# Row transposes of a routed block moved next to those of z, and the last waits for landings moved from GpSimd to the sync engine

## What was changed

Three edits. In each routed block, TensorE does the row transposes of block b+1 right behind the z transposes of block b-1, so one chunk (3 matmuls) of the gate-and-up product now comes behind both and not between them. GpSimd no longer waits, at its end, for the last scatter-adds of the four output buffers, nor signals them as landed. The sync engine instead loads the counts of groups and of the half group, works out the number of blocks, waits for the four buffers' landings itself, and then adds to a semaphore of its own.

```diff
@@ sync engine, at its end
             sp.wait_ge(out_begun, 2 * 16)
-            sp.wait_ge(all_added, 1)
+            groups = sp.value_load(group_count[0:1, 0:1], min_val=1, max_val=GROUPS)
+            half = sp.value_load(half_count[0:1, 0:1], min_val=0, max_val=1)
+            blocks = groups * UNROLL + half * HALF_GROUP + HEAD
+            for buf in range(OUTS):
+                sp.wait_ge(rows_landed[buf], ((blocks + (OUTS - 1 - buf)) // OUTS + SHARED_TURNS) * 16)
+            sp.sem_inc(sp_tick, 1)
@@ TensorE, step of a routed block
                 gate_up(range(0, 1))
                 turn_z(b + (TILES - 1), 1 - par)
-                gate_up(range(1, 2))
                 turn_x(b + 1, (u + 1) % UNROLL, 1 - par, next_turn)
-                gate_up(range(2, DC - 1))
+                gate_up(range(1, DC - 1))
                 next_entry = pe.value_load(table[0:1, ENTRY, bass.ds(b + 1, 1)], min_val=1, max_val=E)
                 gate_up(range(DC - 1, DC)).then_inc(gu_done, 1)
@@ GpSimd, at its end
-            for buf in range(OUTS):
-                landed(end + half * HALF_GROUP, buf)
-            pool.sem_inc(all_added, 1)
```

More of the change, by code:

```diff
@@ L311, in build @@
         o_ready = sem("o_ready")
-        all_added = sem("all_added")
         def quarter(q):
```

## The computation

```
def ffn(hidden_states, gate_w, bias, Wg, Wu, Wd, Sg, Su, Sd):
    x = hidden_states.reshape(-1, 512)
    scores = sigmoid(x @ gate_w.T) + bias
    topk_w, topk_idx = top_k(scores, 4)
    topk_w = topk_w / (sum(topk_w, -1, keepdims=True) + 1e-20)
    cw = sum(one_hot(topk_idx, 16) * topk_w[..., None], axis=1)
    g = einsum('th,eih->eti', x, Wg)
    u = einsum('th,eih->eti', x, Wu)
    zw = silu(g) * u * cw.T[:, :, None]
    out = einsum('eti,ehi->th', zw, Wd)
    return out + silu(x @ Sg.T) * (x @ Su.T) @ Sd.T
result = x + ffn(cond(x, itok), ...)
```

## Baseline

| | before |
|---|---|
| median of 3 runs | 302.67 us |
| the profiled execution, its own time | 302.72 us |
| span in the profile | 300.9 us |
| granted TensorE clock, mean | 0.986 |
| TensorE busy | 278.8 us (93%) |
| VectorE busy | 159.8 us (53%) |
| ScalarE busy | 146.0 us (49%) |
| GpSimd busy | 109.1 us (36%) |
| idle before the z_lo subtraction L786, in all | 39.1 us |
| from the start of the last scatter-add to the end of the span | 300.9 - 291.59 = 9.3 us |

### One profiled run, no edit

The page is one execution under the profiler, slowest core; times in us unless marked ns, Lnnn a source line. Parts: engine busy times, 40 slices in busy tenths (PEclk is TensorE's granted clock), DMA queues, the critical chain, the costliest instruction groups (busy, mean ns, idle before and its releaser), DMA issues.

```text
span 300.9 us, 6038 instructions
## 1 busy us (share of the span) xinstructions
PE 278.8 (93%) x1422; PEld 219.5 (73%) x1423; DVE 159.8 (53%) x322; ACT 146.0 (49%) x298; POOL 109.1 (36%) x94
## 2 busy tenths in 40 slices
PE   6989999998989989899999999989999999999940
PEld 3967887776767667687888788778788788887720
DVE  0893653888787575825534633862656433332310
ACT  3716623323666575646536545854747343333420
POOL 0000000002108146544654565365564555544440
PEclk9999999999999999999999999999999999999995
DMA  7985112005796999999996696596475665646342
GB/s 234 409 342 209 70 39 104 1 2 70 170 329 189 332 280 290 301 258 239 269 314 127 111 319 115 108 288 136 82 132 84 131 105 114 110 100 109 46 61 35
DMA packets 17494, 50.88 MB, mean 169 GB/s; under 512 B 3536, under 2 KB 3536, under 8 KB 17424
## 3 DMA queue, kind: packets, MB, share of 16 engines
q0 software_dynamic: 9744, 22.61, 39.7%
q1 hardware_dynamic: 7136, 25.81, 23.6%
q10 hardware_dynamic: 576, 2.10, 1.8%
HBM read 35.75 MB, written 16.85 MB: 175 GB/s over the span
## 4 chain that ended last, share of the span: by engine, by line
PE 62%; DMA 13%; DVE 10%; issue 4%; ACT 4%; SPq 2%; DVEq 1%; POOL 1%; ACTq 0%; POOLq 0%
PE bank L920 18%; PE bank L922 18%; PE bank L921 17%; DMA raw<-weights 9%; PE bank L1008 5%; DMA wcond<-cond_w 3%; PE bank L985 2%; DVE w_lo L635 2%; PE bank L946 1%; DMA xg<-y_rows,row_i 1%; ACT w_hi L428 1%; DVE z_lo L786 1%; SPq L353 1%; SPq L350 1%; POOL out_rows L1207 1%
## 5 line engine op out<-in xcount | busy, mean ns | idle before, releaser
L1194 POOL DMA_INDIRECT out_rows<-o_sb,row_i x34 | 54.4, 1599 | 38.1 <-issue 17.8
L920 PE MATMUL bank<-w_hi,x_hi 128*128 (+1 forms) x152 | 66.6, 438 | 0.3 <-issue 0.2
L922 PE MATMUL bank<-w_hi,x_lo 128*128 (+1 forms) x152 | 60.0, 395 | 0.0
L921 PE MATMUL bank<-w_lo,x_hi 128*128 (+1 forms) x152 | 59.7, 392 | 0.0
L1177 POOL DMA_INDIRECT xg<-y_rows,row_i x39 | 40.4, 1035 | 50.4 <-DVE acond L801 37.4
L635 DVE TENSOR_TENSOR w_lo<-raw,w_hi (+1 forms) x72 | 45.5, 688 | 12.8 <-ACT w_hi L428 12.4
L428 ACT CAST w_hi<-raw (+1 forms) x72 | 39.9, 621 | 11.1 <-SPq L358 8.5
L465 ACT COPY o_sb<-bank 128x512 f32<-128x512 f32 x46 | 26.9, 585 | 35.9 <-PE bank L922 35.9
L920 PE MATMUL bank<-w_hi,z_hi 128*128 (+1 forms) x92 | 37.8, 411 | 6.3 <-DVE z_lo L786 6.3
L786 DVE TENSOR_TENSOR z_lo<-bank,z_hi 128x256 fp32r<-128x256 f32 x46 | 19.4, 422 | 39.1 <-ACT z_hi L455 37.8
L791 DVE TENSOR_TENSOR x_lo<-bank,x_hi 128x512 fp32r<-128x512 f32 x39 | 26.9, 689 | 23.4 <-ACT x_hi L459 23.3
(11 more groups left out here) (158 smaller groups left out, 380.0 us busy)
## 6 DMA issues: line engine op xcount, KB each, us to landing
raw<-weights SPq DMA_DIRECT2D x24, 768.0 KB, 7.2
y_rows<-y_sb SPq DMA_DIRECT2D x8, 256.0 KB, 2.0
out_rows<-o_sb POOLq DMA_DIRECT2D x8, 256.0 KB, 7.1
xT<-x_t ACTq DMA_DIRECT2D x3, 512.0 KB, 7.8
xg<-y_rows,row_i POOLq DMA_INDIRECT x39, 4.0
out_rows<-o_sb,row_i POOLq DMA_INDIRECT x34, 4.9
xT<-x_t SPq DMA_DIRECT2D x1, 512.0 KB, 7.4
wcond<-cond_w SPq DMA_DIRECT2D x1, 512.0 KB, 9.5
```

The source lines that it names most:

```text
L920: mm(acc, hi(c), wh(c), start=(c == 0), stop=False)
L921: mm(acc, hi(c), wl(c), start=False, stop=False)
L922: last = mm(acc, lo(c), wh(c), start=False, stop=(c == of - 1))
L1194: pool.indirect_dma_start(out=out, out_offset=bass.IndirectOffsetOnAxis(ap=row_i[:, b:b + 1], axis=0), in_=o_sb[:, b % OUTS], in_offset=No ...
```

## Measured

The kernel now needs 0.99% less time.

The changed kernel took 299.66 us, the median of 7 runs (298.99 to 305.31), against 302.95 us for the kernel before (7 runs, 301.98 to 304.01). (The 302.67 us further up are the median of the first three of these seven.) One execution, that of 305.31 us, was a slow one, and all ratios here are taken without slow ones. The ratio is 0.9901, with a 95% interval from 0.9878 to 0.9923: faster by 1.0%, about 3.0 us. The two medians are 3.3 us apart, which lies in that interval. The profiled execution took 299.38 us with a span of 297.6 us; before it was 302.72 us with a span of 300.9 us.

A forecast was written before the change was run, and what follows sets the result against it. TensorE was taken to set the pace in routed blocks, 4.8 us each without a gap. Switch 0, last block about 0.5 us and tail 0.3 us sum to -0.8 us: 302.67 to 301.9 us, range 300.4 to 303.1.

The forecast's parts named there:

- The switch: On TensorE in routed blocks, grouping saves nothing between transposes and matmuls: 0.11 us per transpose both ways, 0 us counted.
- Earlier rows pay only in the last block: x_hi and x_lo come 0.69 us earlier; only in the last block L801 and the scatter-add move up about 0.5 us.
- The tail: Of 9.3 us behind the last scatter-add, GpSimd's counting of four waits and one engine hop go: 0.3 us saved.
- queue steps and a hop: At the program's end, queue steps of 0.1 to 0.2 us and one hop between engines gave the 0.3 us estimate.
- The other side: Late gathers or ScalarE taking x_hi too early cost 38 blocks 0.1 us each: 306 us; slower by over 1%: 0.05.

## Review

### Why the prediction was wrong

The main cause of the measured 3.0 us (1.0%) is, by the traces, the new order on TensorE: with one group of transposes instead of two a routed block takes 4.76 us instead of 4.80 us, and with the end of the last blocks that makes 1.5 us. Next to it, the waits taken from GpSimd make 0.8 us. The prediction had -0.8 us, 301.9 us, with a range of 300.4 to 303.1; the measured 299.66 us lie below it.

**The switch was counted as zero. This is the step that failed.** The prediction took the four matmul starts around each group of transposes, got 0.11 us per transpose for two and for four, and concluded that leaving a group costs nothing. Close to the group that is nearly right. The mean distances of starts in undisturbed blocks give 0.665 us for 2 + 4 transposes apart (0.136 + 0.314 - 0.227 and 0.354 + 0.316 - 0.227) and 0.660 us for six together (0.217 + 0.354 + 0.316 - 0.227). The cost is spread over the matmuls behind it: the 18 matmul spacings that make up the rest of a block take 4.135 us in the kernel before and 4.10 us in the changed one, in the mean 0.2297 and 0.2278 us. Behind the four row transposes the next seven spacings are 0.228 to 0.234 us before and 0.225 to 0.232 us after; far from transposes they are 0.227 us in both. Rows of 0.01 us could not show that, and the prediction took 0.23 us for both. The block period, from the start of one pair of z transposes to the start of the next, shows it: 4.80 us before, 4.76 us after. The 29 periods from the eighth to the 36th, which hardly wait for weights, took 141.71 against 140.77 us; 0.89 of these 0.94 us lie in the 22 undisturbed ones. It held in every trace with either order: with two groups in the old places 141.71 and 141.82 us, with one group 140.77, 140.90, 140.73 and 140.72 us. That is 0.8 to 1.1 us for 29 blocks.

That the grouping does this, and not the earlier x_hi and x_lo, is shown by the run in which the row transposes stood first in a block, apart from z. ScalarE took x_hi directly behind z_hi as in the change, and the undisturbed period was 4.79 us. With three groups it was 4.81 us. A further group is a cost of 0.01 to 0.04 us in undisturbed blocks, where the trace shows no wait of TensorE. This is shown for the undisturbed block only: with the row transposes first the 29 periods took 140.89 us, as the blocks at loop edges got cheaper, by a cause that stays open. What inside TensorE widens the spacings stays open too.

**Earlier rows pay only in the last block: right, and a little too small.** The prediction moved VectorE's product that makes z (L801, now L805) up by 0.5 us. The last period went from 4.74 to 4.11 us, 0.63 us: L805 followed the silu by 0.15 us and not by 0.86, as x_lo and the value loads behind it came early enough. The prediction had left 0.3 us for that distance, as in the blocks before (0.21 to 0.41 us in most), but there too it was the value loads behind x_lo that made it long: in the changed kernel nearly all blocks have 0.15 us. It also carried the gain whole to the last scatter-add, and there 0.28 us went back: ScalarE copies out o_sb ahead of z_hi in both kernels. Before, it began that at 286.64 and took z_hi at 287.45, 0.47 us behind the start of the z transposes (286.98). Now the z transposes came earlier and the copy began only at 284.52, so z_hi was taken 0.77 us behind their start (285.00 - 284.23). The two periods ahead of the last gave 0.25 us more, which the prediction didn't have. The last but one of all periods is 5.26 to 5.29 us in the four traces with one group and 5.52 to 6.37 us in the four others.

**The tail was mis-sized: 0.3 us forecast, 0.8 us measured.** The prediction counted queue steps and a hop, and had nothing behind them at the end of the program. With the sync engine's waits alone the tail from the last scatter-add to the end was 8.35 us, with the order alone 9.4 us. With the whole change and GpSimd's waits put back, though nobody needed its signal, it was 9.3 us. What GpSimd does behind its last wait is a DRAIN in its queue, 4.1 us long in the kernel before (from 296.6 us on, with the span's end at 300.9). Without the wait it begins before the landing (at 288.9 us) and takes 8.5 us, to 297.4 us. That is still 3.2 us behind the end of the sync engine's waits at 294.2 us. So of the 4.1 us about 0.8 to 0.9 are now hidden behind the landing; why not more, the traces don't say.

**The other side didn't come.** No gather was late for transposes one chunk earlier: the idle time before L1012 is 0.0 us, and ScalarE's taking x_hi early didn't hold up z in the steady blocks.

Summed, the trace shows 0.94 + 0.25 + 0.63 - 0.28 = 1.54 us for the order and 0.83 us for the tail, together 2.4 us. The remaining 0.9 us between the two spans lie before period 8, where the blocks wait for weight transfers. The start of that period varied from 128.75 us to 132.8 us between runs with the same order: it is 129.68 us in the kernel before, 128.75 us in the changed one, and 130.09 us in a second trace of the changed one. A second timing of the changed kernel gave 0.9902, a gain of 3.0 us with 2.1 to 3.8 us inside its interval. So 2.4 us is shown, and whether another 0.6 us has a cause or is chance stays open. Timed alone the order gave 0.34% and the sync engine's waits 0.34%, both with intervals from about 0.7% to zero. So the times don't say which half is the larger; that the order is rests on the stretches of the traces.

### What to carry to other kernels

Where TensorE is never idle, read costs from the period of a whole block, averaged over many, and not from the rows around one instruction: 0.04 us in 4.80 us is invisible in rows of 0.01 us and makes 1 us in 30 blocks. Put small matmuls of another kind, such as transposes, into one group between large ones, if what they need is there. At the end of a program let the engine wait that has nothing left to do behind its wait, and look in the queues' own rows at what each engine still runs after its last wait, as here GpSimd with a DRAIN of 4.1 us, of which the change hid 0.8 us.

### What the runs showed of the hardware

A further group of 128-column float32 transposes between 512-column matmuls cost TensorE 0.01 to 0.04 us in a block of 4.8 us. Most of it is in the starts of the matmuls behind the transposes (up to 0.234 us apart, later 0.227 us), at a granted clock of 1.00, the 2.4 GHz level. The Trainium skill, TensorE: Matmul & The Clock Gate, section "Back-to-back issue gap", gives N/2.4 + 2.5 ns for an isolated warm gap, 216 ns for 512 columns, and about 131 ns for a sustained stream. No mean spacing of the 512-column matmuls of a block here came near the second, and 227 ns is above the first; the measurement decides.

Busy time overstated the gain. The first matmuls of the chunks lost 3.4 us of busy time (66.6 to 63.2 us), while the 29 periods from the eighth to the 36th lost 0.94 us: a matmul directly behind transposes is shown with 0.48 us instead of 0.39 us, and part of it overlaps what stands before it. The Trainium skill, Perfetto Trace Analysis, section "Tensor Engine Instruction (MATMUL, LD_WEIGHTS)", says that the end of a TensorE record is an estimate from the instruction's size and the SBUF delay, and not observed. This trace fits that: in the kernel before two transposes are shown with 0.38 us, and the next matmul starts 0.14 us behind the start of the first. So starts were used here throughout.

GpSimd's queue runs a DRAIN at the end of the program. Begun behind the landing of the last scatter-add it took 4.11 to 4.12 us in three traces, begun 0.2 us ahead of that scatter-add's record it took 8.34 to 8.51 us in five. The tail from the last scatter-add to the end was 9.3 to 9.4 us in the former and 8.35 to 8.5 us in the latter.
